# The first NF4 chunk in three parts, rounding on ScalarE, and other places for the second batch's tiles

### What does this kernel compute?

```python
x = x + attn(layernorm(x), wq, wk, wv, wo)   # softmax over 64 keys back, 4 query heads per key head
x = x + ffn(layernorm(x), ...)
def dequant_nf4(q, absmax, shape):
    w = NF4_CODE[q.reshape(-1)]
    w = w.reshape(-1, BLOCK) * absmax[:, None]
    return w.reshape(shape)
def ffn(x):                                  # Wg, Wu: 1792 x 512, Wd: 512 x 1792, dequantised
    return (silu(x @ Wg.T) * (x @ Wu.T)) @ Wd.T
```

### Which lines change?

VectorE does the first chunk of a step in three parts, with the remainders of the transposed weights (`pT`) between them, and the second chunk around `oT(2)`. ScalarE in place of GpSimd rounds the projection and the output weights (but not the first projection weights). The second batch's tiles are transposed and split one place earlier in the step. There are 48 in place of 36 dummy transposes ahead of the first tile, and 10 after each of the first four tiles.

```diff
--- before.py
+++ after.py
@@ -38,7 +38,8 @@
 NF_ITS = MT
 
 
-WARM_UP = 36
+WARM_UP = 48
+WARM_BETWEEN = 10
 
 OUT_BANK = (1, 1, 0, 1)
 
@@ -315,35 +316,23 @@
 
 
                 for k in range(at, to):
+                    cols = slice(512 * k, 512 * k + 512)
                     if i is None and it == 0:
                         if k == 0:
                             pool.wait_ge(sem("first_vk_loaded"), 16)
                         elif k == 2:
                             pool.wait_ge(sem("raw_loaded"), 16)
-                    else:
-                        if k == 0:
-                            pool.wait_ge(sem("raw_loaded"), times(i, 2 * it, 16, 16))
-                        pool.wait_ge(sem("proj_ready"), times(i, 2 * it, 6, k - 5))
-                    cols = slice(512 * k, 512 * k + 512)
-                    waits_end()
-                    pool.tensor_scalar(qkv_hi[:, cols], w_raw[:, cols], 1.0, 0.0, ALU.mult, ALU.add
-                                       ).then_inc(sem("qkv_rounded"), 1)
+                        pool.tensor_scalar(qkv_hi[:, cols], w_raw[:, cols], 1.0, 0.0, ALU.mult, ALU.add
+                                           ).then_inc(sem("qkv_rounded"), 1)
 
                     pool.wait_ge(sem("qkv_rounded"), times(i, 2 * it, PIECES // 2, k + 1))
                     pool.tensor_tensor(qkv_lo[:, cols], w_raw[:, cols], qkv_hi[:, cols].bitcast(F32),
                                        ALU.subtract).then_inc(sem("qkv_split"), 1)
 
             def split_wo(i, it):
-                pool.wait_ge(sem("raw_loaded"), times(i, 2 * it, 16, 32))
-                if i is not None or it > 0:
-
-                    pool.wait_ge(sem("out_ready"), times(i, 2 * it, 4, 0))
-                waits_end()
+
                 for k in range(GROUP):
                     raw = w_raw[:, D * k:D * k + D]
-                    pool.tensor_scalar(wo_hi[:, k, :], raw, 1.0, 0.0, ALU.mult, ALU.add
-                                       ).then_inc(sem("wo_rounded"), 1)
-
                     pool.wait_ge(sem("wo_rounded"), times(i, 2 * it, GROUP // 2, k + 1))
                     pool.tensor_tensor(wo_lo[:, k, :], raw, wo_hi[:, k, :].bitcast(F32),
                                        ALU.subtract).then_inc(sem("wo_split"), 1)
@@ -524,9 +513,27 @@
                 act.dma_start(vshift[64:128, :, 4 * u:4 * u + 4, :].bitcast(F32),
                               vtile[0:64].bitcast(F32)).then_inc(sem("v_shifted"), 16)
 
+            def round_qkv(i, it, at, to):
+                act.wait_ge(sem("raw_loaded"), times(i, 2 * it, 16, 16))
+                for k in range(at, to):
+                    cols = slice(512 * k, 512 * k + 512)
+
+                    act.wait_ge(sem("proj_ready"), times(i, 2 * it, 6, k - 5))
+                    copy(qkv_hi[:, cols], w_raw[:, cols]).then_inc(sem("qkv_rounded"), 1)
+
+            def round_wo(i, it):
+                act.wait_ge(sem("raw_loaded"), times(i, 2 * it, 16, 32))
+                if i is not None or it > 0:
+
+                    act.wait_ge(sem("out_ready"), times(i, 2 * it, 4, 0))
+                for k in range(GROUP):
+                    copy(wo_hi[:, k, :], w_raw[:, D * k:D * k + D]).then_inc(sem("wo_rounded"), 1)
+
             def step(i, c, ahead=True, extra={}):
 
+
                 first = i is None and c == 0
+                even = c % 2 == 0
 
                 def point(name):
                     for f, t in extra.get(name, ()):
@@ -561,6 +568,10 @@
                 exps(0)
                 exps(1)
                 exps(2)
+                if even:
+                    round_wo(i, c // 2)
+                elif ahead:
+                    round_qkv(i, c // 2 + 1, 2, PIECES)
                 if ahead:
                     v_copy(i, c + 1)
                     k_copy(i, c + 1)
@@ -588,11 +599,13 @@
                     vtile_hi(i, c + 1)
                     q_copy(i, c + 1, 3)
                     shift_v(i, c + 1)
+                    if even and (i is not None or c + 2 < STEPS):
+                        round_qkv(i, c // 2 + 1, 0, 2)
                 point("query3")
 
             def four(f, t):
 
-                return {"query1": [(f, t)], "query2": [(f, t + 1)], "out0": [(f, t + 2)], "query3": [(f, t + 3)]}
+                return {"keys": [(f, t)], "query0": [(f, t + 1)], "query1": [(f, t + 2)], "query2": [(f, t + 3)]}
 
             stds(0, 4, 4)
             for t in range(4):
@@ -711,7 +724,7 @@
                 dve.scalar_tensor_tensor(L[4], L[4], 0.0, L[5], ALU.max, ALU.max)
                 dve.tensor_tensor(L[6], L[6], L[7], ALU.max).then_inc(sem("nf_quarters"), 1)
 
-            def nf_combine(i, it, m):
+            def nf_halves(i, it, m):
 
                 L = [nf_line[:, m % 2, j, :] for j in range(8)]
 
@@ -719,6 +732,9 @@
                 dve.tensor_tensor(L[1], L[0], L[2], ALU.min)
                 dve.tensor_tensor(L[5], L[4], L[6], ALU.max).then_inc(sem("nf_halves"), 1)
 
+            def nf_scaled(i, it, m):
+
+                L = [nf_line[:, m % 2, j, :] for j in range(8)]
                 dve.wait_ge(sem("nf_halves"), times(i, 2 * it, NF_PER_STEP, m + 1))
                 dve.tensor_tensor(L[3], L[1], L[5], ALU.add).then_inc(sem("nf_coded"), 1)
 
@@ -776,14 +792,15 @@
                     dve.wait_ge(sem("oT_rounded"), times(i, c, 4, j + 1))
                     rest(o_slot(oT_lo, j), o_psum(j), o_slot(oT_hi, j)).then_inc(sem("oT_split"), 1)
 
-                def chunk(place):
+                def chunk(place, *parts):
                     if nf[place]:
                         it, m = c // 2, u * NF_PER_STEP + place - 1
                         if m < 0:
                             it, m = it - 1, NF_CHUNKS - 1
-                        nf_least(i, it, m)
-                        nf_combine(i, it, m)
-
+                        for part in parts:
+                            part(i, it, m)
+
+                point("start")
                 softmax(0)
                 softmax(1)
                 recip(0)
@@ -796,25 +813,28 @@
                 softmax(3)
                 recip(2)
                 point("keys")
-                chunk(0)
+                chunk(0, nf_least)
                 pT(0)
                 pT(1)
                 point("query0")
+                chunk(0, nf_halves)
                 recip(3)
                 oT(0)
                 pT(2)
                 point("query1")
+                chunk(0, nf_scaled)
                 oT(1)
                 pT(3)
                 point("query2")
-                chunk(1)
+                chunk(1, nf_least)
                 oT(2)
+                chunk(1, nf_halves, nf_scaled)
                 residual(i, c, 0)
                 point("out0")
                 oT(3)
                 if ahead:
                     values_lo(i, c + 1)
-                chunk(2)
+                chunk(2, nf_least, nf_halves, nf_scaled)
                 point("query3")
                 residual(i, c, 1)
 
@@ -869,8 +889,10 @@
 
             def four(f, n, t):
 
-                return {"keys": [(n, t), (n, t + 1)], "query1": [(f, t)], "query2": [(n, t + 2), (f, t + 1)],
-                        "out0": [(n, t + 3), (f, t + 2)], "query3": [(f, t + 3)]}
+                return {"start": [(n, t), (n, t + 1)] if t == SEQ_TILES else [],
+                        "query0": [(f, t), (n, t + 2)], "query1": [(f, t + 1), (n, t + 3)],
+                        "query2": [(f, t + 2)], "out0": [(f, t + 3)],
+                        "query3": [(n, t + 4), (n, t + 5)] if t == SEQ_TILES else []}
 
             rstds(SEQ_TILES, TILES, 3)
             step(None, 2 * N_KV - 2, extra=four(norm1_lo, normalise1, SEQ_TILES))
@@ -1155,13 +1177,17 @@
 
             def four(f, t):
 
-                return {"query1": [(f, t)], "query2": [(f, t + 1)], "out0": [(f, t + 2)], "query3": [(f, t + 3)]}
+                return {"keys": [(f, t)], "query0": [(f, t + 1)], "query1": [(f, t + 2)], "query2": [(f, t + 3)]}
 
             pe.wait_ge(sem("ident_ready"), 1)
-            for _ in range(WARM_UP):
-                pe.transpose(ps_p[1][:, 0:P], ident[:], ident[:])
+            def keep_warm(n):
+                for _ in range(n):
+                    pe.transpose(ps_p[1][:, 0:P], ident[:], ident[:])
+
+            keep_warm(WARM_UP)
             for t in range(4):
                 tile1(t)
+                keep_warm(WARM_BETWEEN)
             pe.wait_ge(sem("xnT_split"), 4)
             values_of(None, 0)
             keys_of(None, 0)
```

### What did one profiled run look like?

The page is one execution under the profiler, slowest core; times in us unless marked ns, Lnnn a source line. Parts: engine busy times, 40 slices in busy tenths (PEclk is TensorE's granted clock), DMA queues, the critical chain, the costliest instruction groups (busy, mean ns, idle before and its releaser), DMA issues.

```text
span 1720.4 us, 26998 instructions
## 1 busy us (share of the span) xinstructions
PE 1654.2 (96%) x8452; PEld 1399.1 (81%) x8452; DVE 1115.3 (65%) x1959; ACT 554.9 (32%) x1634; POOL 1000.8 (58%) x1442
## 2 busy tenths in 40 slices
PE   8989999999999999999999999999899999999999
PEld 6877888888888787788888888888788888888887
DVE  5787778788778787877877888754753323333233
ACT  3443443444343343344444434444420000000000
POOL 3857776776777566766867677643313424434331
PEclk9999999999999999999999999999999999999999
DMA  5222323222232223222223222112011010010002
GB/s 183 67 65 84 101 65 95 71 75 64 84 101 69 80 64 94 68 75 65 75 75 98 83 81 80 58 50 74 12 38 37 0 37 26 10 37 2 35 0 98
DMA packets 57998, 110.71 MB, mean 64 GB/s; under 512 B 7392, under 2 KB 41696, under 8 KB 53856
## 3 DMA queue, kind: packets, MB, share of 16 engines
q1 hardware_dynamic: 48736, 94.40, 16.4%
q10 hardware_dynamic: 9216, 15.73, 3.7%
HBM read 79.17 MB, written 15.20 MB: 55 GB/s over the span
## 4 chain that ended last, share of the span: by engine, by line
PE 72%; DVE 18%; issue 5%; POOL 3%; ACT 1%; DMA 1%; SPq 0%; POOLq 0%; DVEq 0%; ACTq 0%
PE ps_r L967 33%; PE ps_o L967 12%; PE ps_p L967 9%; PE ps_s L967 9%; PE ps_s L1088 6%; DVE nf_line L712 2%; DVE nf_line L720 2%; DVE nf_line L710 2%; PE ps_p L1102 2%; DVE masked_s L752 1%; DVE nf_line L711 1%; DVE nf_line L719 1%; DVE rowmax L758 1%; DVE nf_line L723 1%; DVE pT_lo L703 1%
## 5 line engine op out<-in xcount | busy, mean ns | idle before, releaser
L967 PE MATMUL ps_r<-xnT_hi,qkv_hi 128*128 128x512 f32 x768 | 315.2, 410 | 1.4 <-DVE xnT_lo L683 1.4
L967 PE MATMUL ps_r<-xnT_lo,qkv_hi 128*128 128x512 f32 x768 | 302.1, 393 | 0.0
L967 PE MATMUL ps_r<-xnT_hi,qkv_lo 128*128 128x512 f32 x768 | 302.0, 393 | 0.0
L382 POOL TENSOR_TENSOR probs<-probs,rsum 128x512 f32<-128x512 f32 x128 | 136.8, 1070 | 210.4 <-DVE rsum L768 208.1
L541 ACT ACTIVATE probs<-masked_s,negmax 128x128 f32<-128x128 f32 x512 | 199.2, 395 | 133.5 <-DVE negmax L760 133.3
L438 POOL TENSOR_SCALAR hT_hi<-h_full 128x512 fp32r<-128x512 f32 x56 | 95.2, 1699 | 212.3 <-DVE h_full L910 212.3
L967 PE MATMUL ps_r<-wo_hi,oT_hi 128*128 128x512 f32 x512 | 207.2, 405 | 0.0
L967 PE MATMUL ps_r<-wo_lo,oT_hi 128*128 128x512 f32 x512 | 201.4, 393 | 0.0
L967 PE MATMUL ps_r<-wo_hi,oT_lo 128*128 128x512 f32 x512 | 200.7, 392 | 0.0
L367 POOL TENSOR_SCALAR nf_line<-nf_line 128x256 f32<-128x256 f32 x420 | 178.6, 425 | 26.3
L910 DVE TENSOR_TENSOR h_full<-ps_p,silu_g 128x512 f32<-128x512 f32 x56 | 38.7, 692 | 218.0 <-PE ps_p L967 217.9
(11 more groups left out here) (96 smaller groups left out, 3759.1 us busy)
## 6 DMA issues: line engine op xcount, KB each, us to landing
w_raw<-w_qkv_dram SPq DMA_DIRECT2D x15, 1536.0 KB, 6.3
w_raw<-w_o_dram SPq DMA_DIRECT2D x16, 1024.0 KB, 4.8
vshift<-vtile ACTq DMA_DIRECT2D x48, 256.0 KB, 3.4
nf_q<-codes_dram SPq DMA_DIRECT2D x84, 128.0 KB, 2.2
nf_am<-absmax_dram SPq DMA_DIRECT2D x168, 64.0 KB, 2.6
w_ffn_dram<-nf_line SPq DMA_DIRECT2D x84, 128.0 KB, 1.8
w_raw<-w_ffn_dram SPq DMA_DIRECT2D x7, 1536.0 KB, 6.2
out_dram<-resid SPq DMA_DIRECT2D x16, 256.0 KB, 2.0
```

The costliest lines, as they stand in the source:

```text
L382: pool.tensor_tensor(p, p, rsum[:, j, :, None].broadcast_to([P, 4, P]), ALU.mult).then_inc(sem("normalised"), 1)
L967: last = pe.matmul(ps, s, m, start=(a == 0), stop=(a == n - 1))
```

### How fast was the old version?

| what | value |
|---|---|
| time, median of 3 runs | 1724.92 us (1723.34 to 1725.89) |
| the profiled execution: time, span | 1722.5 us, 1720.4 us |
| busy TensorE, VectorE, GpSimd, ScalarE | 96%, 65%, 58%, 32% |
| 300 to 600 us: busy TensorE, VectorE, ScalarE, GpSimd | 287.91, 239.24, 123.86, 217.32 us |
| 14 to 20 us: granted TensorE clock | 0.61 |
| chain from 14.95 us: 36 projection matmuls | 10.18 us (later, 12 take 2.75 us) |
| GpSimd rounding, 300 to 600 us: projection weights x24, output weights x16 | 16.3 us, 12.6 us |
| the copy of the values on ScalarE, 300 to 600 us: wait for TensorE | 18.1 us in 8 |
| query product that starts at 352.53 us: 12 matmuls | 2.75 us |
| high parts of the attention weights' transposes, ScalarE | 352.48 to 353.57 us |

### What happened to the run time?

The kernel now needs 3.5% less time.

| kernel | median | range | runs |
|---|---|---|---|
| before | 1725.34 us | 1723.34 to 1725.89 | 4 |
| changed | 1663.78 us | 1663.47 to 1664.14 | 4 |

The ratio is 0.9647, 95% interval 0.9632 to 0.9662: 61.6 us less, where 43 were forecast and 54 was the most that the range allowed. The two profiled executions span 1720.4 and 1661.7 us, 58.7 us apart.

A forecast was written before the change was run, and what follows sets the result against it. TensorE was taken to set the pace in the attention stage. From 1724.9 us, 36, 3 and 2 were subtracted for 1684, with 2 us more at stake either way; the forecast was 1682 us, range 1671 to 1698.

The forecast's parts named there:

- The main cause: Attention stage, even step: VectorE finishes the first NF4 chunk's last four operations before the remainders, though the high parts are ready.
- the regular wait: TensorE's wait for the second remainder of the transposed attention weights, 39.0 us in 29 places over the kernel.
- 36 for the wait: Taking remainders after four of the first chunk's eight operations removes TensorE's 39 us wait almost whole, say 36 us.
- 3 for the rounding: First iteration, TensorE waiting for split weights between 76 and 92 us: rounding on ScalarE may give 3 us.
- 2 for the tiles and dummies together: Dummy transposes at the first product and the second batch's moved tiles: 2 us gained together.
- the slow first products: Kernel start: the first 36 matmuls exceed three times 2.75 by 1.9 us, which dummy transposes may give back.
- the forecast cost of up to 1 us: Kernel start: the added dummy transposes cost up to 1 us before the first product.
- The third chunk of an even step: First chunk scaled some 4 us later, its buffer reloaded later; this chunk may wait 1 to 2 us, mostly hidden.
- the strongest way to a slower kernel: Even step's end: ScalarE blocks on the 6.3 us weight load, 2 to 3 us in 14 pairs, about 1735; slower 0.05.

### Why was the prediction right in its cause and too small in its size?

**The main cause, as forecast.** TensorE waited in every step for the remainders of the attention weights, because VectorE first did the whole first NF4 chunk. With VectorE's order changed and nothing else, the kernel took 1682.62 us in place of 1723.47: 40.9 of the 61.6 us. Regular steps went from 37.3 and 37.8 us (odd, even) to 36.3 and 35.9, and TensorE had no idle time in them. The trace of before named this wait with 39.0 us in 29 places, and the prediction took 36 of it. Between the traces the new order made the 23 regular steps 30.4 us shorter, the two steps with the second batch's tiles 4.8, and the rest of the kernel 5.6. The remainders of an even step ended where the forecast had them, 4.5 us after the copy of the values in place of 4.4. The idle time alone was a little too small a price: TensorE's idle time in the even step was 37.80 - 36.19 = 1.61 us, but the step became 1.9 us shorter, since its busy time also fell, from 36.19 to 35.90 us.

**The step that failed: everything besides the regular wait was given 5 us, and the runs give it 21.** The sum of the prediction was 36 for the wait, 3 for the rounding, and 2 for the tiles and dummies together; the order alone gave 40.9 of the 61.6 us, and 20.7 remain for the rest.

- *The tiles of the second batch.* Moved alone, they gave 11.8 us; on top of the other parts, 6.3. The two steps with tiles took 44.8 and 41.7 us before, and 37.8 each after the whole change; with the order and the rounding changed and the tiles where they were, they took 41.7 and 39.3 at a full clock, so the 5.4 us that their places gave there were waiting of TensorE. This could be read before the run: such a step's extra work on TensorE is only four groups of transposes of 0.44 us, 1.8 us; two regular steps took 37.3 + 37.8 = 75.1 us, so that of the excess of 11.4 us 3.6 were work. TensorE was idle for 8.2 us in the two steps against 2.7 in two regular ones, 5.5 us more, and most of what is left is a stretch at the lower clock (granted 0.96 over 44.8 us, an estimated 1.8 us). The chain there showed VectorE's normalisations ahead of the chunk and the scores waiting for the last tile's remainder. The prediction did not look at these two steps by themselves.
- *The rounding.* It was priced by the first iteration, 3 us, because TensorE was to wait for split weights between 76 and 92 us. That was misread: its one wait there was for VectorE's remainder of the attention weights, the wait that was counted already, as TensorE's timeline in the kernel before has it:

```profile
88.21 0.39 PE L967 MATMUL ps_o<-pT_hi,vshift 128*128 128x256 f32 x1 [1.97 <-DVE pT_lo L703]
```

Alone the rounding did gain 2.6 us by 162 us, but it gave 17.7 us in all, and 10.5 of the 17.0 us between its trace and that of before lie in the odd steps. There the stretch of VectorE's work that TensorE waits for ran beside GpSimd's work on the weights: the same operation of a chunk takes 0.42 us when GpSimd does nothing that disturbs it and up to 1.5 us beside its two-operand remainders. With the rounding gone from between them, GpSimd was through with them earlier in an odd step; in an even step four remainders of the output weights still covered the chunk, and 1.7 us of idle time stayed. With VectorE's order changed first, the regular steps had almost no wait left to shorten, and most of the 8.9 us that the rounding then gave was at the start of the first and above all (4.2 us) of the second batch. The parts overlap: they add up to 40.9 + 17.7 + 11.8 = 70.4 us alone, and with the 3.6 us of the dummies to 74.0, against 61.6 in one.
- *The clock.* The prediction counted only the slow first products. TensorE was busy for 25.2 us in stretches at the lower of its two clock levels before and for 9.7 us after, which at half speed makes an estimated 7.8 us lost less. It is not simply the 9.0 us by which its busy time fell. The busy time of regular steps fell at a full clock too, by 0.16 us in an odd step and 0.29 in an even one (an estimated 6 us over the 14 pairs), and the added dummies put back an estimated 5.7 us (10 of them take 1.09). With the order alone the busy time fell by 6.9 us, while the mean granted clock went only from 0.992 to 0.993. The clock plays a part between the parts of the change as well: the stretch from 105 to 125 us, after a wait of TensorE of 3.2 us for VectorE, had a granted clock of 0.91 before, and 0.83 in the kernel without moved tiles and dummies, where that wait was 3.5 us; in the changed kernel it is 2.3 us and the clock stays at 1.00. That the shorter wait is what kept the clock up is not shown by a run of its own. The busy time by stretch of the kernel before, and below it that of the changed one (stretch, its length, busy us and instructions of TensorE, its weight loads, VectorE, ScalarE, GpSimd, then the granted clock, DMA share, GB/s):

```profile
14.00:20.00 6.00, 5.05 (x15) 4.04 (x16) 5.25 (x12) 0.74 (x3) 5.75 (x7) 0.61 1.02 346
105.00:125.00 20.00, 16.79 (x84) 14.22 (x83) 17.91 (x42) 8.31 (x28) 8.55 (x15) 0.91 0.17 46
```

```profile
14.00:20.00 6.00, 5.68 (x34) 4.75 (x33) 4.62 (x12) 1.31 (x3) 5.73 (x7) 1.00 1.00 345
105.00:125.00 20.00, 17.74 (x94) 14.76 (x94) 18.08 (x36) 12.72 (x43) 9.83 (x11) 1.00 0.04 14
```

- *The dummy transposes.* Without them the changed kernel took 3.6 us more, with an uncertainty of a microsecond or two. The first 36 products took 8.50 us with them, and 10.02 to 11.02 in the six traces without them (10.18 before). They started at 16.11 us with them and between 14.95 and 16.33 without, and with them the chain to the first product runs through the dummies, so that the forecast cost of up to 1 us was not refuted. What the forecast left out is their later effect: against the kernel with the same order and rounding but without them, the lead is 1.3 us at 80 us and 5.1 us at 155 us. The TensorE page of the Trainium skill ("TensorE: Matmul & The Clock Gate", section "What's actually happening") says that the reduced rate is the default and that recent activity of the array lifts it. The trace agrees: the granted clock from 14 to 20 us is 0.61 before, 0.50 without the added dummies and 1.00 with them, that is, between 1.2 and 2.4 GHz or at one of them.

**The feared costs did not come.** The third chunk of an even step was to wait 1 to 2 us for its lines; it waits 0.18 us. GpSimd's wait for the reloaded buffers did grow (128.2 us in 55 waits, from 97.1 in 28), but it has the room. ScalarE was to be blocked at the end of even steps by the load of 6.3 us in the strongest way to a slower kernel; the sum given for it was wrong too, since 2 to 3 us in each of 14 pairs on top of 1724.9 us make 1753 to 1767 and not 1735. That load now takes 6.7 us, and ScalarE, busy 38% in place of 32%, holds no one up: no regular step has an idle TensorE. In front of the copy of the values it used up what it had been idle for: its wait there fell from 71.2 us in total to 11.0.

**What stays open.** The tiles' places gave 5.4 us in the two steps themselves, but the changed kernel then loses 0.9 us against the one without them and without the added dummies in the two steps from which the second batch begins, and it was not tried why. Nor was it tried why a wait of 2.2 to 2.3 us of TensorE is followed by a reduced clock in some places (near 690 us in the changed kernel) and not in others (near 108 us in the same run). That the dummies act near 110 us by another phase of VectorE's work and of the clock is only argued; shown is where the gain lies.

### What carries over to other kernels?

When one engine sets the pace and all its idle time stands in front of one product, ask which work of lower priority stands ahead of that product's last input on its own engine, and split that work around it; here eight operations cut in three gave two thirds of the gain, with no work removed. Then cost the irregular steps separately, by their length against a regular step, for a step that is 4 to 7 us longer than its neighbours can be worth as much as several regular gaps. And expect several remedies for one wait to overlap: of 74 us that the parts gave one by one, 62 were left together.

### What did the runs show of the hardware?

- VectorE's two-operand operations on 128x256 float32 in its own memory took 0.42 us alone and 1.2 to 1.5 us beside GpSimd's two-operand operations, three to four times as long, while the remainders that read one operand from TensorE's result banks kept their time: in the changed kernel two took 1.29 us from 337.81 us on, wholly beside GpSimd's remainders of the output weights (334.13 to 339.71 us), and with the rounding moved alone two took 1.28 us from 312.60 us on, while GpSimd did nothing. The "GPSIMD Engine Reference" of the Trainium skill, section "Specifications", says that GpSimd shares its memory interfaces with VectorE and that the contention concerns VectorE instructions with two SBUF inputs or in a two-port mode. The traces agree for both kinds of operand.
- A wait of 1.61 us of TensorE lengthened a step by 1.9 us: the busy time around it was 0.29 us longer too, at a granted clock of 1.00 in both.
- TensorE's clock fell to half mostly after single waits of 1.9 to 4.7 us, though not after each of them (1.97 us near 87 us and 2.27 us near 647 us before were not followed by it), and never in the regular steps with their waits of up to 1.7 us. The records of the kernel before have seven stretches at the lower level ahead of the end, those of the changed one two; this is a part of the gain that no row of waits shows.
